# FFN weight halves by casting transfers, and a new order of norms, projection and copies between self and cross attention

**Trace summary.** The page is one execution under the profiler, slowest core; times in us unless marked ns, Lnnn a source line. Parts: engine busy times, 40 slices in busy tenths (PEclk is TensorE's granted clock), DMA queues, the critical chain, the costliest instruction groups (busy, mean ns, idle before and its releaser), DMA issues.

```text
span 202.1 us, 4385 instructions
## 1 busy us (share of the span) xinstructions
PE 166.7 (82%) x1751; PEld 108.1 (53%) x1751; DVE 119.8 (59%) x259; ACT 110.8 (55%) x211; POOL 85.2 (42%) x83
## 2 busy tenths in 40 slices
PE   7284998989896599406999879998899789999992
PEld 2042867574664237203666668854566456665661
DVE  3549936966641305066708455488978797666542
ACT  2163173848669255343686997474447645544550
POOL 1568193708545001537124244017454435455440
PEclk9858599999999679965599999999999999999997
DMA  5950000000220100231000000000000000100001
GB/s 156 324 216 0 0 3 5 0 3 5 67 62 3 52 0 3 75 104 52 13 10 3 0 0 6 0 0 5 0 3 0 0 0 5 52 3 0 0 3 52
DMA packets 6901, 6.50 MB, mean 32 GB/s; under 512 B 737, under 2 KB 5313, under 8 KB 6881
## 3 DMA queue, kind: packets, MB, share of 16 engines
q1 hardware_dynamic: 6480, 5.69, 9.4%
q10 hardware_dynamic: 400, 0.53, 0.9%
HBM read 5.70 MB, written 0.52 MB: 31 GB/s over the span
## 4 chain that ended last, share of the span: by engine, by line
PE 51%; DVE 17%; issue 10%; ACT 10%; POOL 6%; DMA 4%; POOLq 1%; DVEq 0%; ACTq 0%
PE bank L957 7%; PE bank L958 7%; PE bank L959 7%; DVE xn_sb L671 5%; PE bank L1236 4%; PE bank L1161 3%; DVE sh L717 3%; PE bank L1171 3%; DVE t L693 2%; DMA x_sb<-x_dram 2%; PE bank L984 2%; PE bank L975 2%; PE bank L1240 2%; PE bank L1220 2%; PE bank L1080 2%
## 5 line engine op out<-in xcount | busy, mean ns | idle before, releaser
L351 POOL TENSOR_TENSOR qG<-qG 128x512 f16<-128x512 f32 (+1 forms) x26 | 30.1, 1159 | 38.4 <-ACT qG L556 38.3
L549 ACT ACTIVATE qG<-bank 128x512 f32<-128x512 f32 (+1 forms) x28 | 16.7, 597 | 24.4 <-PE bank L959 24.4
L830 DVE TENSOR_TENSOR qG<-bank,qG 128x512 f32<-128x512 f32 (+1 forms) x28 | 19.3, 690 | 12.9 <-PE bank L959 11.5
L556 ACT CAST qG<-qG 128x512 f16<-128x512 f32 (+1 forms) x28 | 17.2, 613 | 5.5 <-DVE qG L834 3.5
L1236 PEld LDWEIGHTS bank<-wd_sb,qG 128*128 128x128 f16 (+1 forms) x224 | 14.7, 98 | 6.3 <-ACT qG L556 0.8
L1236 PE MATMUL bank<-wd_sb,qG 128*128 128x128 f16 (+1 forms) x224 | 17.1, 219 | 0.6 <-ACT qG L556 0.6
L717 DVE TENSOR_REDUCE sh<-bank 128x8 f32<-128x512 f32 x16 | 9.9, 684 | 10.6 <-PE bank L1031 10.6
L834 DVE TENSOR_TENSOR qG<-bank,qG 128x512 f32<-128x512 f32 x22 | 15.2, 691 | 0.8
L735 DVE TENSOR_REDUCE ls<-ex 128x8 f32<-128x512 f32 x8 | 5.5, 682 | 14.9 <-ACT ex L492 14.9
L513 ACT COPY Vx<-bank 64x256 f32<-64x256 f32 x32 | 11.7, 367 | 2.6 <-PE bank L1015 2.4
L358 POOL TENSOR_TENSOR ex<-ex,rs 128x512 f32<-128x512 f32 x8 | 8.3, 1043 | 11.4 <-DVE rs L736 11.4
(11 more groups left out here) (139 smaller groups left out, 424.3 us busy)
## 6 DMA issues: line engine op xcount, KB each, us to landing
stage<-w_gate_dram SPq DMA_DIRECT2D x3, 256.0 KB, 6.4
stage<-w_up_dram SPq DMA_DIRECT2D x3, 256.0 KB, 2.6
stage<-w_down_dram SPq DMA_DIRECT2D x3, 256.0 KB, 3.1
x_sb<-x_dram SPq DMA_DIRECT2D x2, 256.0 KB, 5.6
out_dram<-x_sb SPq DMA_DIRECT2D x2, 256.0 KB, 2.3
ctxT_sb<-ctxT_dram ACTq DMA_DIRECT2D x1, 384.0 KB, 4.5
sel_sb<-selector_dram SPq DMA_DIRECT2D x1, 352.0 KB, 6.2
PT<-attn_w_dram SPq DMA_DIRECT2D x1, 320.0 KB, 5.8
```

Of the source, the lines that this page charges most:

```text
L351: nc.gpsimd.tensor_tensor(hs[0:r, u % 2, 1, :], hh[0:r, u % 2, :], hs[0:r, u % 2, 0, :], ALU.subtract).then_inc(h_lo, 1)
L549: nc.scalar.activation(sg[0:r, u % 2, :], gbank(u)[0:r, :], ACT.Silu).then_inc(sg_ready, 1)
L556: nc.scalar.copy(hs[0:r, u % 2, 0, :], hh[0:r, u % 2, :]).then_inc(h_hi, 1)
L830: nc.vector.tensor_tensor(dst, ubank(u)[0:r, :], sg[0:r, u % 2, :], ALU.mult).then_inc(hu_ready, 1)
```

**Starting point.**

| | us |
|---|---|
| median of three runs (200.65, 202.52, 202.95) | 202.52 |
| the profiled execution, its own time | 203.9 |
| its span in the trace | 202.1 |

**Computes.**

```
x = x + self_attention(layernorm(x))        # 16 heads of 8, rotary, biases
x = x + cross_attention(layernorm(x), ctx)  # 8 heads of 64, ctx is 16 x 64 x 96
x = x + ffn(layernorm(x))                   # 2 shared + 8 routed SwiGLU experts, F = 176
# ffn: sum_i swiglu_i(x) + sum_e Wte[:, e] * swiglu_e(x),
#      Wte = the two largest softmax(x @ gate_w), divided by their sum
# swiglu(x) = (silu(x @ wg) * (x @ wu)) @ wd
```

**Patch.**

1. The upper halves of the three weight sets are loaded by GpSimd's own queue: `load_hi` issues four transfers (one for gate, one for up, two for down) that read f32 from DRAM and write f16 to SBUF. They stand on GpSimd after `mask_q(0)`. The 13 casts on ScalarE are gone. The f32 chunks still come through staging for the lower halves, and `split_chunk(c)` now waits for its chunk and for the whole upper half of its set.
2. The 13 subtractions stand earlier and in other places on GpSimd.
3. Between self and cross attention the lists of TensorE, VectorE and ScalarE have a new order, and MISC with it.

The core of the diff (MISC's table and the rest of the three lists are left out):

```diff
+            def load_hi(i):
+                hi = (wg_sb, wu_sb, wd_sb)[i]
+                if i < 2:
+                    nc.gpsimd.dma_start(hi[:, 0, :], (w_gate, w_up)[i]).then_inc(hi_in[i], 16)
+                else:
+                    nc.gpsimd.dma_start(hi[:, 0, 0:(KT - 1) * D].rearrange("p (k d) -> p k d", d=D),
+                                        w_down[0:(KT - 1) * P].rearrange("(k p) d -> p k d", p=P)).then_inc(hi_in[i], 16)
+                    nc.gpsimd.dma_start(hi[0:last, 0, (KT - 1) * D:], w_down[(KT - 1) * P:FT]).then_inc(hi_in[i], 16)
...
             def split_chunk(c):
-                pool.wait_ge(chunk_hi, c + 1)
+                landed(pool, c)
+                i = (wg_sb, wu_sb, wd_sb).index(dst)
+                pool.wait_ge(hi_in[i], 16 if i < 2 else 32)
...
-            def chunk_float16(c):
-                _, dst, r, cols = CHUNKS[c]
-                landed(act, c)
-                nc.scalar.copy(dst[0:r, 0, cols], stage[c % 2][0:r, 0:cols.stop - cols.start]).then_inc(chunk_hi, 1)
...
@@ vector @@
-                    divide_o(3)
                     normalise(2, x2_sb)
                     rest_xnT(2)
+                    divide_o(3)
             shift(0)
+            add_x2(1)
+            statistics(3, x2_sb)
             shift(1)
             sums(0)
-            add_x2(1)
-            statistics(3, x2_sb)
-            sums(1)
             normalise(3, x2_sb)
             shift(2)
+            sums(1)
             rest_xnT(3)
...
@@ tensor @@
             context_values(3)
-            context_keys(4)
+            transpose_xn(2, 0)
             attend(3)
-            turn_o(3)
-            transpose_xn(2, 0)
             cross_queries(0)
-            context_keys(5)
+            turn_o(3)
             cross_scores(0)
+            project_o(1)
             cross_scores(1)
-            context_keys(6)
-            project_o(1)
+            context_keys(4)
             cross_scores(2)
+            context_keys(5)
             cross_scores(3)
-            context_keys(7)
             transpose_p(0)
-            context_values(4)
             transpose_xn(2, 1)
+            context_values(4)
             transpose_p(1)
             cross_attend(0)
             cross_queries(1)
             transpose_p(2)
+            context_keys(6)
+            cross_attend(1)
+            context_keys(7)
+            cross_project(0)
             cross_scores(4)
+            context_values(5)
             cross_scores(5)
```

More of the change, by code:

```diff
@@ L56 @@
          ("q_2", 7), ("cv_0", 5), ("kx_2", 5), ("v_1", 5), ("k_3", 6), ("q_3", 7), ("cv_1", 5), ("kx_3", 5),
[L57 to L64, removed]
+         ("cv_2", 6), ("wo_0", 5), ("cv_3", 7), ("ln2_0", 5)]
+        + [(f"xq_0_{i}", 6 + i % 2) for i in range(HP)] + [("wo_1", 6), ("kx_4", 7), ("kx_5", 6), ("ln2_1", 7),
+                                                          ("cv_4", 6)]
+        + [(f"xq_1_{i}", 7 - i % 2) for i in range(HP)] + [("kx_6", 7), ("kx_7", 6), ("xwo_0", 7), ("cv_5", 6),
+                                                          ("xwo_1", 7), ("cv_6", 6), ("cv_7", 7), ("xwo_2", 6)]
+        + [(f"xwo_{p}", 6 + p % 2) for p in range(3, 6)] + [("ln3_0", 6), ("xwo_6", 7), ("gate_0", 6),
+                                                           ("xwo_7", 7), ("wt_0", 6), ("ln3_1", 7),
+                                                           ("gate_1", 6), ("wt_1", 7)])
 MISC_AT = {name: (bank - 5, sum(b == bank for _, b in MISC[:at])) for at, (name, bank) in enumerate(MISC)}
@@ L185, in decoder_layer @@
         chunk_in = [sem(f"chunk_in{i}") for i in range(2)]
-        chunk_hi = sem("chunk_hi")
+        hi_in = [sem(f"hi_in{i}") for i in range(3)]
         chunk_lo = sem("chunk_lo")
@@ L383, in _ @@
             mask_q(0)
+            for i in range(3):
+                load_hi(i)
             mask_k(1)
@@ L390, in _ @@
                                     ALU.add).then_inc(xb_ready, 1)
+            split_chunk(0)
             mask_k(2)
             mask_q(2)
+            for c in range(1, 4):
+                split_chunk(c)
             mask_k(3)
             mask_q(3)
-            for c in range(3):
+            for c in range(4, 7):
                 split_chunk(c)
@@ L400, in _ @@
             x2_bias(0)
-            for c in range(3, 9):
+            for c in range(7, 10):
                 split_chunk(c)
+            inverse_std(3)
             for p in range(NT):
                 divide(p)
[L405 to L410, removed]
+                if p in (1, 2, 3):
+                    split_chunk(p + 9)
+                if p == 4:
                     x2_bias(1)
@@ L413, in _ @@
                     inverse_std(4)
-                if p in (4, 5):
-                    split_chunk(p + 7)
             for u in range(2 * KT - 2):
@@ L585, in _ @@
                     copy_v(1)
-                    chunk_float16(0)
                 if quad == 2:
@@ L589, in _ @@
                     copy_kx(3)
[L590 to L595, removed]
+            bias_ot(2)
+            copy_cv(3)
+            copy_xnT(2, 0)
+            copy_xq(0)
+            bias_ot(3)
+            cross_exponentials(0)
             copy_kx(4)
-            copy_xnT(2, 0)
-            bias_ot(3)
-            copy_xq(0)
+            cross_exponentials(1)
             copy_kx(5)
[L601 to L608, removed]
             copy_t(0)
+            cross_exponentials(2)
             copy_xnT(2, 1)
             copy_cv(4)
-            cross_exponentials(2)
-            chunk_float16(10)
-            copy_xq(1)
             copy_t(1)
@@ L617, in _ @@
             cross_exponentials(3)
-            copy_cv(5)
[L619 to L629, removed]
+            copy_xq(1)
+            copy_t(2)
+            copy_kx(6)
+            copy_otx(1)
+            copy_kx(7)
+            cross_exponentials(4)
+            copy_cv(5)
+            copy_t(3)
+            cross_exponentials(5)
+            copy_otx(2)
+            copy_cv(6)
+            cross_exponentials(6)
+            copy_cv(7)
+            copy_t(4)
+            copy_otx(3)
+            cross_exponentials(7)
+            for p in range(5, NT):
+                copy_t(p)
+                copy_otx(p - 1)
+            copy_xnT(3, 0)
+            copy_otx(NT - 1)
             router_exp(0)
@@ L1284, in _ @@
             context_values(3)
+            transpose_xn(2, 0)
+            attend(3)
+            cross_queries(0)
+            turn_o(3)
+            cross_scores(0)
+            project_o(1)
+            cross_scores(1)
             context_keys(4)
-            attend(3)
-            turn_o(3)
-            transpose_xn(2, 0)
-            cross_queries(0)
+            cross_scores(2)
             context_keys(5)
-            cross_scores(0)
-            cross_scores(1)
-            context_keys(6)
-            project_o(1)
-            cross_scores(2)
             cross_scores(3)
-            context_keys(7)
             transpose_p(0)
+            transpose_xn(2, 1)
             context_values(4)
-            transpose_xn(2, 1)
             transpose_p(1)
@@ L1304, in _ @@
             transpose_p(2)
+            context_keys(6)
+            cross_attend(1)
+            context_keys(7)
+            cross_project(0)
             cross_scores(4)
+            context_values(5)
             cross_scores(5)
[L1307 to L1311, removed]
             transpose_p(3)
             cross_attend(2)
+            cross_project(1)
+            cross_scores(6)
+            context_values(6)
             cross_scores(7)
-            cross_project(1)
             context_values(7)
```

**Forecast.** ScalarE's casts, waiting for chunks, delay the first cross exponential, and through VectorE's list TensorE idles from 84 to 92 us. Steps through the passage sum to 10.5 us won: 202.5 - 10.5 = 192.0 us, range 187.5 to 198.0.

**After the run.** The edit saved 3.9% of the run time.

The changed kernel takes **193.76 us** (median of four runs, 193.61 to 195.41); the kernel before took 202.37 on the same chip (200.65 to 202.95). The ratio is 0.961, with a 95% interval of 0.953 to 0.969: 8.6 us less, where 10.5 were forecast. The profiled execution, the longest of the four, took 195.41 us, where 193.4 was worked out for it; its span in the trace is 193.5, where it was 202.1, so the two traces differ by the same 8.6 us.

The account below looks back on a forecast made before the run.

Parts of the forecast that it names:

- The issues: Four transfers issued by GpSimd ahead of mask_k(1): about 5 us in all, costing nothing under a cover of 9.1 us.
- The rival of issues that hold GpSimd: Each us of issuing beyond 9.1 delays first_scores(1) by one; up to 208.5 us; chance of slower 0.06, within 1% 0.05.
- The rival of issues kept waiting by VectorE: Each of four issues sits through a VectorE group, 15.8 us of issuing; gain 3.8, 198.7 us; chance 0.03.
- Step 1: normalise(2) on VectorE no longer waits for divide_o(3), takes 2.68 us beside GpSimd's work, done at 64.3 against 66.67.
- 65.6 for that case: End of normalise(2) if it waits for the bias row and loses each next turn to a subtraction; total 193.3 us.
- Step 2: TensorE turns the tokens (1.03), then does attend(3) (2.05); cross_queries(0) starts at 67.5, before 69.36: 1.9 us won.
- rival of a clock that stays down: Low clock from 62 to the end of cross_queries(1), or ScalarE's new list binds; gain 4.5 to 8.5; chance 0.16.
- its own case: The prediction's main outcome for the whole kernel: gain 8.5 to 12.5 us, 190 to 194 us, chance 0.56.
- the first rival: TensorE's clock stays up through the cross queries: 12.5 to 15 us won, 187.5 to 190 us; chance 0.14.
- Steps 3 to 8: From the first cross queries to the first FFN matmul: the passage's later times, ending in 10.5 us less.
- Step 6: ScalarE must make copy_kx(6) and copy_kx(7) before cross_scores(4): 96.2 against 104.05, only 7.9 us won after 12.
- Steps 2, 4 and 5: Start of cross_queries(0) 1.9 us earlier, second norm's statistics after add_x2(1) 10.2 earlier, cross_queries(1) 12 earlier.

Follow-up runs that it names:

- order only: The kernel before with the new order of TensorE, VectorE and ScalarE, weights still cast on ScalarE and GpSimd's list as before; 198.92 us.
- gap filled: The changed kernel with 12 matmuls that feed nothing, made by TensorE while it waits for normalise(2); 190.21 us.
- keys early: Changed kernel with attend(3) before the turning, GpSimd held until normalise(2) ends, keys 4 and 5 before the first cross queries, 6 and 7 in their places; 187.18 us.
- casts only: The kernel before with GpSimd's casting transfers of the upper halves and without ScalarE's casts, all other lists as before; 194.39 us.
- attend first: The changed kernel with attend(3) again ahead of the turning of the tokens on TensorE; 190.09 us.
- both: The changed kernel with attend(3) ahead of the turning, and GpSimd's bias row and subtractions held until normalise(2) is done; 191.01 us.

**Why the prediction was right, and where it was off.**

**The cause of the gain: right.** The casts on ScalarE with their waits for chunks kept the first exponential, and through VectorE's list TensorE, waiting. ScalarE makes that exponential at 78.23 now, and no longer behind a cast; taking away the casts alone brings as much as the whole change.

**The issues: right.** 3.1 us where 5 was taken, and 3.1 + 1.92 + 3.07 = 8.1 us of cover where 9.1 was. The rival of issues that hold GpSimd fell by the price; its rule, one us for each us beyond the cover, holds, and the clock comes on top. The rival of issues kept waiting by VectorE didn't happen either: they follow one another with no gap.

**Step 1: 0.6 us short.** `normalise(2)` ended at 64.92, where 64.3 was forecast. Its company costs 2.06 us (3.17 against 1.11), not 1.57. The four pieces one by one:

```profile
L675 DVE TENSOR_SCALAR xn_sb<-x_sb,mv,rstd x4: 334/914/1235, 61.8 to 64.6; 128x128 f32<-128x128 f32 x4
```

In order they take 1235, 643, 1186 and 334 ns, and GpSimd's bias row and two subtractions beside the first three take 1.25, 0.60 and 1.14 us; the last begins as GpSimd's last ends (63.43 + 1.14 = 64.57). In order only, where the bias row alone stands beside the norm, one piece takes 1224 ns and the other three 330 to 334. GpSimd's instructions keep the lengths that they have elsewhere. That fits the exclusive lock of the Trainium skill (SBUF — State Buffer, SBUF: two separate sides) with every turn lost, better than an even slowing of both. The prediction doubted that every turn is lost; its 65.6 for that case came out too late because it counted the four pieces' own 1.11 us on top of the turns.

**Step 2: the term that was mis-sized.** `attend(3)` was put at 2.05 us, its duration in the old place, and took 3.61 at half the clock: 1.56 of the 2.1 us by which `cross_queries(0)` came late (69.62 against 67.5). The kernel before had a low stretch too, behind `attend(3)`; in the change it begins earlier, and `attend(3)` stands in it. The prediction saw that the gap ahead of the turning grows, and used it as an argument against a higher clock; its rival of a clock that stays down did name longer attends, but the sum kept 2.05. That rival came about in part: the clock was low from 65 to 75 us, and back at 1.00 for `cross_queries(1)`. The gain of 8.6 us is at the lower edge of the 8.5 to 12.5 that the prediction gave its own case, so that it stayed inside is partly luck. With the gap filled, `cross_queries(0)` starts at 67.64, and the first rival (187.5 to 190) nearly comes about, at 190.2.

**Steps 3 to 8: right in their lengths, late by the same two us.**

| | forecast | measured | late by |
|---|---|---|---|
| cross_queries(0) | 67.5 | 69.62 | 2.1 |
| cross_scores(0) | 73.2 | 75.65 | 2.5 |
| add_x2(1) | 76.2 | 78.76 | 2.6 |
| cross_queries(1) | 87.5 | 89.71 | 2.2 |
| cross_scores(4) | 96.2 | 97.93 | 1.7 |
| transpose_p(4) | 105.7 | 107.97 | 2.3 |
| first FFN matmul (131.85 - 10.5) | 121.35 | 123.27 | 1.9 |

Step 6's give-back was named in advance, and keys early shows it at 2.35 us. But step 6 added up ScalarE's copies; the larger part is the keys' matmuls on TensorE, 1.9 us.

**What the sum hid.** Steps 2, 4 and 5 credit the new order with some us of its own. Beside casts only it does win 2.2 at the second queries and loses them at step 6. The prediction priced the change as one, so it never asked what the casts alone would give, and would have missed that the reordering was worth nothing beside them. Two of the order's own costs, the norm beside GpSimd and the gap with its clock, kept it from paying: without the one the passage is 59.76, without the other 58.73, against 63.14 in casts only.

**Left open:** the traces show the low clock behind the gap and not with the gap filled in the changed kernel; how often the other executions of "attend first" and "both" meet it is not seen. Casts only has a low stretch as well (granted clock 0.53 from 66 to 70 us) and was not run with a filling, so what the order is worth at an equal clock is not shown.

**What to carry to other kernels.**

When a change has two parts that act on the same wait, price each alone: the second finds little of it left, and brings its own costs. When an order opens a gap on TensorE, price what runs behind the gap at the lower clock too; work that is needed anyway, such as keys for later tiles, fills the gap and also clears the place on TensorE where it used to be in the way. Before moving elementwise work on VectorE beside GpSimd's, compare its duration with company and without.

**What the runs showed of the hardware.**

- A transfer issued by GpSimd that casts f32 to f16 held it 0.55 to 1.18 us here; 1664 rows of 128 elements took 1.18, and 128 rows of 1760 took 0.81 and 0.55. The transfers landed 5.4 to 8.6 us after the issue; SP's first chunks, which the earlier trace rows shows at 6.4, took 6.7 in this kernel.

```profile
wg_sb<-w_gate_dram POOLq DMA_DIRECT2D x1, 440.0 KB, 5.4
...
wd_sb<-w_down_dram POOLq DMA_DIRECT2D x1, 24.0 KB, 8.6
```

- Matmuls that feed nothing made the kernel 3.6 us faster by the median and 4.35 by the passage: the granted clock from 66 to 80 us was 1.00 with them and 0.69 without.
- VectorE's `normalise`, four instructions of 0.33 to 0.35 us each when alone, took as long as the GpSimd instructions beside it, one by one (1.24, 0.64 and 1.19 us for the first three, beside 1.25, 0.60 and 1.14), while these kept their length.
- The FFN took 70.2 to 70.3 us in all eleven kernels, however the passage before it went.
